# Score matmuls of the front layers issued over the four row groups in turn, with new written orders

## The edit

In both score steps the loop over the row groups becomes the innermost one. Before, all eight (or four) matmuls of one row group came one after another; now each matmul on row group 0 is followed by its like on groups 1, 2 and 3. The four signals move to the last matmul on each bank, so they come one after another at the end of the step. Instructions, operands and waits at the head of the step are the same.

```
-                    for g in range(4):
-                        rows = slice(32 * g, 32 * g + 32)
-                        for c in range(DC):
-                            for m in range(4):
-                                u, b = divmod(m, 2)
+                    for c in range(DC):
+                        for m in range(4):
+                            u, b = divmod(m, 2)
+                            for g in range(4):
+                                rows = slice(32 * g, 32 * g + 32)
                                 last = nc.tensor.matmul(group[g][b * SEQ:(b + 1) * SEQ, u * JOB + c * P:u * JOB + (c + 1) * P],
                                                         qT[s][rows, u, c, b * SEQ:(b + 1) * SEQ], kT[s][rows, c, :, m * SEQ:(m + 1) * SEQ],
                                                         start=True, stop=True)
-                        last.then_inc(filled[4 + g], 1)
+                                if (c, m) == (DC - 1, 3):
+                                    last.then_inc(filled[4 + g], 1)
```

`resampler_scores` is changed alike (c, then b, then g). Besides, the orders of PE, DVE, ACT and SP are written anew for the front layers; POOL's is the same. Every step is still there; many stand some places earlier or later. The first and a later line of PE's table:

```
-xt0:0 kk0:0 ct:0 qq0:0 vv0:0 ct:1 ss0:0 kk1:0 xt0:1 xt0:2 kk0:1 qq0:1 vv0:1 ct:2 kk0:2 ss0:1 qq0:2 kk1:1 tp00:0 tp01:0
+xt0:0 kk0:0 ct:0 qq0:0 vv0:0 ss0:0 kk1:0 ct:1 xt0:1 kk0:1 qq0:1 xt0:2 vv0:1 kk0:2 ss0:1 ct:2 kk1:1 qq0:2 tp00:0 tp01:0
...
-qq0:6 at10:4 tp12:4 tp13:4 dn3:3 at11:4 kk0:6 ta1:4 vv0:6 tp10:5 ct:7 tp11:5 yy1:4 at10:5 tp12:5 tp13:5 ss0:6 xt2:4
+qq0:6 at10:4 tp12:4 tp13:4 dn3:3 at11:4 kk0:6 ta1:4 vv0:6 tp10:5 ct:7 tp11:5 yy1:4 at10:5 ss0:6 kk1:6 xt2:4 up0:4
```

More of the change, by code:

```diff
@@ new lines @@
+tp02:0 tp03:0 vv0:2 at00:0 at01:0 vv1:0 ss0:2 ta0:0 kk1:2 yy0:0 tp00:1 tp01:1 tp02:1 tp03:1 at00:1 at01:1 xt1:0 vv1:1
+ta0:1 qq1:0 yy0:1 ss1:0 tp00:2 tp01:2 xt1:1 at00:2 qq1:1 tp02:2 tp03:2 ss1:1 at01:2 vv1:2 tp10:0 ta0:2 tp11:0 tp12:0
+yy0:2 at10:0 tp13:0 at11:0 tp10:1 tp11:1 ta1:0 yy1:0 xt1:2 at10:1 tp12:1 qq1:2 tp13:1 ct:3 ss1:2 xt2:0 at11:1 up0:0
+up1:0 up2:0 up3:0 dn0:0 dn1:0 ta1:1 dn2:0 ct:4 dn3:0 xt0:3 tp10:2 yy1:1 kk0:3 qq0:3 tp11:2 tp12:2 tp13:2 at10:2 xt2:1
+ss0:3 kk1:3 up0:1 up1:1 up2:1 up3:1 dn0:1 dn1:1 at11:2 dn2:1 ta1:2 dn3:1 xt0:4 tp00:3 yy1:2 tp01:3 kk0:4 tp02:3 tp03:3
@@ new lines @@
+qq0:4 ct:5 vv0:3 xt2:2 ss0:4 at00:3 at01:3 up0:2 ta0:3 up1:2 up2:2 up3:2 dn0:2 dn1:2 kk1:4 dn2:2 xt0:5 dn3:2 qq0:5
+kk0:5 yy0:3 ss0:5 kk1:5 vv1:3 xt1:3 tp00:4 tp01:4 vv0:4 qq1:3 at00:4 tp02:4 tp03:4 vv0:5 ss1:3 at01:4 vv1:4 ta0:4
+tp00:5 tp01:5 tp02:5 tp03:5 at00:5 yy0:4 at01:5 vv1:5 ta0:5 tp10:3 tp11:3 yy0:5 at10:3 tp12:3 tp13:3 xt1:4 at11:3
+ta1:3 qq1:4 yy1:3 xt1:5 ss1:4 ct:6 qq1:5 xt2:3 up0:3 up1:3 up2:3 up3:3 dn0:3 dn1:3 ss1:5 xt0:6 dn2:3 tp10:4 tp11:4
+qq0:6 at10:4 tp12:4 tp13:4 dn3:3 at11:4 kk0:6 ta1:4 vv0:6 tp10:5 ct:7 tp11:5 yy1:4 at10:5 ss0:6 kk1:6 xt2:4 up0:4
@@ new lines @@
+up1:4 up2:4 up3:4 dn0:4 dn1:4 tp12:5 dn2:4 tp13:5 tp00:6 xt0:7 at11:5 tp01:6 tp02:6 tp03:6 ta1:5 at00:6 at01:6 dn3:4
+ta0:6 qq0:7 yy1:5 kk0:7 yy0:6 Lt:8 ss0:7 xt2:5 vv1:6 up0:5 up1:5 xt1:6 up2:5 up3:5 dn0:5 dn1:5 qq1:6 tp00:7 tp01:7
+tp02:7 tp03:7 kk1:7 ss1:6 dn2:5 dn3:5 Ct:8 vv0:7 Kk:8 Vv1:8 tp10:6 tp11:6 Qq:8 at00:7 at01:7 Ss0:8 at10:6 ta0:7 vv1:7
+tp12:6 tp13:6 yy0:7 Ss1:8 at11:6 Vv0:8 ta1:6 Tp00:8 yy1:6 xt1:7 Tp01:8 Tp02:8 Tp03:8 Ct:9 qq1:7 Lt:9 At0:8 ss1:7 xt2:6
+Vv1:9 up0:6 Qq:9 up1:6 up2:6 up3:6 dn0:6 dn1:6 Tp10:8 Tp11:8 Tp12:8 Tp13:8 dn2:6 At1:8 dn3:6 Ta:8 tp10:7 tp11:7 Kk:9
@@ new lines @@
+mk03:3 sh0:3 sj00:3 sj01:3 no11:2 yo:1 re1:2 pt01:3 la2:2 ke0:4 pt03:3 lb2:2 ce:5 la0:5 lb0:5 mk00:4 no00:3 mk01:4
+no01:3 mk02:4 mk03:4 sh0:4 sj00:4 sj01:4 ke1:4 yo:2 ke0:5 re0:3 la1:3 mk00:5 mk01:5 lb1:3 ke1:5 mk02:5 mk03:5 pt01:4
+sh0:5 no00:4 sj00:5 pt03:4 sj01:5 mk10:3 no01:4 mk11:3 mk12:3 mk13:3 pt01:5 sh1:3 re0:4 pt03:5 no00:5 sj10:3 no01:5
+sj11:3 pt11:3 la1:4 re0:5 lb1:4 no10:3 pt13:3 la1:5 no11:3 lb1:5 re1:3 la2:3 mk10:4 ce:6 lb2:3 mk11:4 la0:6 mk12:4
+mk13:4 lb0:6 sh1:4 sj10:4 sj11:4 mk10:5 mk11:5 mk12:5 mk13:5 pt11:4 sh1:5 pt13:4 no10:4 yo:3 no11:4 sj10:5 sj11:5
@@ L1091, in step @@
                         takes(4 + g, f"Ss{u}:{j:x}")
-                    for g in range(4):
-                        rows = slice(32 * g, 32 * g + 32)
-                        for c in range(DC):
-                            for b in range(PER_TILE):
-                                m = 2 * u + b
+                    for c in range(DC):
+                        for b in range(PER_TILE):
+                            m = 2 * u + b
+                            for g in range(4):
+                                rows = slice(32 * g, 32 * g + 32)
                                 last = nc.tensor.matmul(group[g][b * SEQ:(b + 1) * SEQ, c * JOB:(c + 1) * JOB],
@@ L1099, in step @@
                                                         start=True, stop=True)
-                        last.then_inc(filled[4 + g], 1)
+                                if (c, b) == (DC - 1, PER_TILE - 1):
+                                    last.then_inc(filled[4 + g], 1)
                 return step
```

118 lines of the change are left out of this document (50 added, 68 removed).

## The computation

```
def attention(q, k, v, mask):
    scores = jnp.einsum('bhqd,bhkd->bhqk', q, k) / jnp.sqrt(jnp.float32(HD))
    scores = scores * mask - 10000.0 * (1.0 - mask)
    probs = jax.nn.softmax(scores, axis=-1)
    return jnp.einsum('bhqk,bhkd->bhqd', probs, v)
```

## The kernel as it stood

| | |
|---|---|
| median of 3 runs | 2377.77 us |
| lowest and highest | 2377.41 and 2378.65 us |
| the profiled execution | 2378.71 us |
| its span in the trace | 2376.1 us |
| PE busy | 2221.2 us (93%) |
| DVE busy | 1237.2 us (52%) |
| ACT busy | 948.1 us (40%) |

### Profiler output for the unedited kernel

How to read it: one execution, slowest core, us unless ns; L and a number is a source line. 1 busy time by engine, 2 the same in 40 slices (tenths; PEclk the granted TensorE clock), 3 DMA queues, 4 the chain that set the end, 5 groups by cost and what they waited for, 6 DMA issues and landing times. The chain is left out here.

```text
span 2376.1 us, 41148 instructions
## 1 busy us (share of the span) xinstructions
PE 2221.2 (93%) x15874; PEld 1763.4 (74%) x15874; DVE 1237.2 (52%) x2696; ACT 948.1 (40%) x2585; POOL 317.3 (13%) x626
## 2 busy tenths in 40 slices
PE   7899999999979999999999899999999979879975
PEld 6788888788866777777777577777777766656754
DVE  7867767576633333333333233333333317797786
ACT  3344444545523333333333233333333334444442
POOL 2111111010100000000000000000000014332330
PEclk9899999999989999999999999999999989889987
DMA  6000000020005000000000300000000010000000
GB/s 238 9 24 16 22 25 20 16 99 10 10 26 215 14 10 4 13 13 13 13 0 5 80 14 0 13 13 13 13 0 13 5 32 1 10 10 6 9 1 14
DMA packets 60087, 62.96 MB, mean 26 GB/s; under 512 B 16000, under 2 KB 57024, under 8 KB 58304
## 3 DMA queue, kind: packets, MB, share of 16 engines
q1 hardware_dynamic: 59968, 61.29, 7.9%
HBM read 50.79 MB, written 10.49 MB: 26 GB/s over the span
## 5 line engine op out<-in xcount | busy, mean ns | idle before, releaser
L1421 ACT ACTIVATE l2a_exps<-l2a_ps_s,l2a_shift 128x65 f32<-128x65 f32 x512 | 154.4, 314 | 299.6 <-DVE l2a_shift L1481 299.6
L1410 ACT ACTIVATE l2a_qT<-l2a_ps_q,cols 128x256 f32<-128x256 f32 x256 | 107.5, 471 | 393.0 <-PE l2a_ps_q L1555 393.0
L1607 PE MATMUL l2a_ps_y<-shared,l2a_oT 128*128 128x256 f32 x1024 | 242.4, 380 | 1.1 <-ACT l2a_oT L1427 1.1
L1469 DVE TENSOR_SCALAR l2a_kT<-l2a_ps_k,cols 128x256 f32<-128x256 f32 x256 | 112.1, 479 | 194.8 <-PE l2a_ps_k L1555 193.7
L1607 PEld LDWEIGHTS l2a_ps_y<-shared,l2a_oT 128*128 128x128 f32 x1024 | 184.6, 190 | 21.3 <-ACT l2a_oT L1427 1.5
L1495 DVE COPY l2a_pT<-l2a_ps_p 64x256 f32<-64x256 f32 x256 | 107.9, 421 | 122.4 <-PE l2a_ps_p L1586 120.7
L1477 DVE TENSOR_REDUCE l2a_row_max<-l2a_ps_s 128x4 f32<-128x260 f32 x128 | 54.9, 429 | 191.7 <-PE l2a_ps_s L1578 191.7
L1596 PE MATMUL l2a_ps_o<-l2a_pT,l2a_v 128*128 128x128 f32 x1024 | 148.1, 288 | 0.0
L1384 POOL TENSOR_TENSOR l2a_learned<-l2a_exps,l2a_inv_sum 128x4 f32<-128x4 f32 x128 | 26.1, 204 | 871.9 <-DVE l2a_probs L1488 871.9
L1596 PEld LDWEIGHTS l2a_ps_o<-l2a_pT,l2a_v 128*128 128x128 f32 x1024 | 124.0, 191 | 8.8
L1555 PEld LDWEIGHTS l2a_ps_k<-l2a_cT,shared 128*128 128x128 f32 x512 | 97.9, 191 | 38.3 <-issue 27.8
(11 more groups left out here) (265 smaller groups left out, 4366.9 us busy)
## 6 DMA issues: line engine op xcount, KB each, us to landing
f_c_tile<-in_ctx SPq DMA_DIRECT2D x16, 256.0 KB, 4.1
between<-f_final SPq DMA_DIRECT2D x16, 256.0 KB, 2.1
l2a_c_tile<-in_ctx SPq DMA_DIRECT2D x16, 256.0 KB, 2.7
shared<-in_l_wo SPq DMA_DIRECT2D x2, 2048.0 KB, 17.9
inside<-l2a_y_out SPq DMA_DIRECT2D x16, 256.0 KB, 2.2
f_x_tile<-in_x SPq DMA_DIRECT2D x8, 256.0 KB, 5.4
shared<-in_l_w SPq DMA_DIRECT2D x2, 1024.0 KB, 10.7
l_mlp_w<-in_l_mlp_w SPq DMA_DIRECT2D x2, 1024.0 KB, 10.9
```

The lines of the kernel that those rows point to most:

```text
L1410: last = nc.scalar.activation(qT[:, n, :], ps_q[:, n * ROUND:(n + 1) * ROUND], ACT.Identity, bias=col(f"l2_bq{a + 1}", 2 * p + n), scale=1.0)
L1421: nc.scalar.activation(exps[:, m, :], ps_s[:, m * KEYS:(m + 1) * KEYS], ACT.Exp, bias=shift[:, m:m + 1], scale=scale, accum_out=row_sum[:, ...
L1469: last = nc.vector.tensor_scalar(kT[:, n, :, 0:SEQ], ps_k[:, n * ROUND:(n + 1) * ROUND].rearrange("d (m k) -> d m k", k=SEQ), col(f"l2_bk{ ...
L1607: nc.tensor.matmul(ps_y[:, u * DIM:(u + 1) * DIM], oT[:, n, u].rearrange("d b q -> d (b q)"), wo[:, 2 * p + n, :], start=(p == 0 and n == ...
```

## Measured

Faster: a run takes 0.66% less time than it did.

The changed kernel takes 2360.56 us in the median of six runs (2356.43 to 2362.86), the kernel before 2377.59 beside it (2370.87 to 2378.65). The ratio is 0.9934, with a 95% interval of 0.9920 to 0.9949: 0.66% faster, 17.0 us between the medians. The forecast was 2362.2, so the total is right to 1.6 us. The experiments show that this is partly luck: the loop is worth 16 to 22 us with the old orders, where I had 15.6 in the sum, and the new orders, which I took at nothing, cost 4 to 7 us.

What follows compares the result with a forecast made beforehand. PE was taken to bound most of the front layers and everything behind them. Full stages 12.9, filling stage 2.0 and the stage from 210.30 us 0.7 sum to 15.6 us: 2377.8 - 15.6 = 2362.2 us, range 2352 to 2374.

Steps and rivals of the forecast that it cites:

- The step, 1.43 us saved: Decoder score step: row groups running together cut it from 2.52 to 1.09 us, in each of 16 steps.
- The full stages, nine steps whole: Stages from 110.70 and 251.90 us, where PE is full or nearly: nine steps' saving arrives whole, 12.9 us.
- The stage from 210 us, 0.7 for two steps: Stage from 210.30 to 251.90 us: two score steps could bring 0 to 2.9 us; 0.7 taken.
- The filling stage, 2.0: From 18.79 to 110.70 us, while the pipeline fills: five steps could bring 0 to 7.2 us; 2.0 taken.
- The new orders, 0: Rewritten orders of steps in the front layers: no net gain or loss, 6 us either way.
- The rival "slower": Filling stage and turn from decoder to resampler: new orders make PE wait for inputs; 2384 us and more, chance 0.08.
- The clock, 0 with 3.4 either way: Half-clock stretches in the front: 3.4 us could come back or be lost; 0 taken.
- The rival at 2369: DVE takes over wherever it is dense, so only six steps keep their saving, 8.6 us; chance 0.12.
- The full gain's 22.9 us: Rival: the filling stage and the next keep their savings too, or orders and clock help as much; 2355 us, chance 0.17.
- The front end at 688 us: Sign in the profile after: the front layers end at about 688 us instead of 704.
- the 40 that I had named as the sign of trouble: PE's idle in the front above 40 us, with the step at 1.1 us, would point to DVE or the orders.

Runs made afterwards that it cites:

- e1: Changed kernel with the five order tables of the kernel before, so the new loop alone: 2355.66 us, ratio 0.9906 to the kernel before.
- e11: Changed kernel with the old loop in three score steps only, the cross-attention scores of jobs 3, 4 and 5: 2356.63 us in one run.
- e9: Changed kernel with old orders up to job 2's cross-attention scores and again from job 6's scores on, new between: 2355.26 us, ratio 0.9916.
- e4: Changed kernel with old orders of PE, DVE and ACT ahead of job 2's cross-attention scores, new ones behind: 2353.88 us, ratio 0.9908.
- e2: Kernel before with the new order tables and its old loop, so the new orders alone: 2386.54 us, ratio 1.0039.
- e5: Changed kernel with the decoder's score step issuing two row groups at a time instead of four: 2364.46 us, ratio 0.9951.
- e8: Changed kernel with score matmuls issued twice in the four decoder steps of the stage behind the filling stage: 2362.99 us in one run.

## Afterwards

### Why the prediction was right, and where it was only lucky

- **The step, 1.43 us saved.** Right in mechanism and nearly in size: 1.38, since the successor comes at 1.14 and not at 1.09 us. The equal end for equal columns on each row group nearly held (L1097 was the right neighbour). What it left out is that 64 records pass and not 32, which is the likely source of the 0.05; no run has the one without the other. By the 60 cycles of the Trainium skill, TensorEngine Tiling (Array Packing), Instruction Overhead, I had estimated 1.6 us for 64 records of 25 ns; the trace has 14.7 ns for each on average, and eight of them start within 0.05 us, so it disagrees.
- **The full stages, nine steps whole.** B gave 5.1 of 5.7 in the kernel after, and 4.1 with the old orders (e1), where PE idles 1.9 us in it and not 0.8. D gave 0.1 to 0.2 of 4.3 in the kernel after, but 3.0 in e1. I took the three steps whole; with the old orders 1.0 us of them went into a wait for DVE behind `ss0:7` that the kernel before doesn't have. Of the rest, 1.1 us is the eight transposes that the new orders do in D, and the other part is the new orders' waits, which were not in the sum.
- **The stage from 210 us, 0.7 for two steps.** Too small. By the cut of C the forecast is 2.1, and 9.2 came. e11 prices the three steps at 3.9 to 4.1, whole. Two half-clock stretches, 6.8 us, went, which is about 3.4 back, 1.1 us of transposes went to D, and PE's idle fell by 1.1. The wait for ACT, 1.40 us, that "would grow by what is saved" didn't: it is 1.11 us at 245.39 in the kernel after, and idle in the stage was 6.5 us before and 5.4 after.
- **The filling stage, 2.0.** The loop gives 2.1 to 4.9 with the old orders (e1, e9, e4; the least with the most time at half clock) and 3.5 to 6.8 with the new (e2 against the six traces), inside the bounds of 0 to 7.2, and more than 2.0 in the main. PE's wait of 5.52 us is still 5.52 us in the kernel after (at 102.37), as argued. The stage is 2.5 and 4.4 us longer than before in the two traces of the changed kernel all the same, for the orders.
- **The new orders, 0.** This is the step that failed. Measured alone: 9.3 us slower with the old loop, 4 to 7 with the new. The bound of 6 us either way, from one longest wait, was about large enough with the new loop; the value was not right. I argued from the one wait that goes, 0.88 us; it went, and 0.67 and 1.11 came behind it, and in the filling stage PE's idle is 18.7 to 19.9 us where it is 16.0 to 17.1 with the old orders. The rival "slower" described the mechanism and the place (the filling stage) for a larger cost than came: it wanted four waits of 5.52 us, and what came is worth about one.
- **The clock, 0 with 3.4 either way.** C and E have 10.3 us less at half clock, about 5 us back; A has 6.8 more, about 3.4 lost. The same code differs by as much from run to run: the second trace of the kernel after has none in E, the first 10.2 us.
- **DVE.** Not the new bound of a full stage: busy 70.7 of 96.4 in B and 74.4 of 94.9 in D, though single waits of PE for DVE came (0.67 and 0.81 us in D). The rival at 2369 is out. The full gain's 22.9 us is near what the loop alone does by time, 20.1 to 22.3, but up to 6 us of that is the clock, which this rival had named only as help.
- **The total.** The loop's share was put up to 7 us too low (1 if the clock is reckoned out), the orders' cost 4 to 7 too low, and the clock gave back what was left open. That the errors cancel to 1.6 us is luck. The front end at 688 us is inside 686.6 to 691.8 of two traces of the same code, and the idle of 37.5 us is just under the 40 that I had named as the sign of trouble. It was a sign.

### What to carry to other kernels

When matmuls use only some rows of the array, write the loop over row groups innermost: groups written one after another run mostly alone. Price a table of orders apart from the edit that it comes with, by running each alone; here the new table lost in waits a quarter or more of what the edit brings. In a stage where the engines wait for one another by turns, read the gain from which wait ends last, and don't expect all busy time taken from one engine to shorten it: of 6.9 us of PE's work taken out of A, 3 to 4 came back as idle. When kernels with different orders are put beside each other by stage, check that each stage holds the same work; here eight transposes crossed a cut and made 1.1 us of gain in one stage and of loss in the next. Compare time at half clock before you credit a gain to an edit.

### What the runs showed of the hardware

- In this step the four row groups hold work back separately, and TensorE went past a group's waiting matmuls when six of its sixteen records had not started, with one group at a time (before) and with two (e5): eight matmuls in a row on each group delay the next group by 0.50 us, where their starts take 0.82 us. Fully interleaved, 64 float32 records of 128 columns start within 0.94 us, the first eight within 0.05 us.
- The clock makes the same code differ. The part behind the front, the same in all kernels, took 1665.5 to 1672.1 us, with 102.9 to 119.9 us at half clock. The least and the most go together, though in between they don't strictly (1668.8 us with 116.5 in e1, 1668.9 with 106.5 in the kernel after). Those 6.6 us are larger than most single terms here, so a term of 2 or 3 us can be read in a stage of the trace, but not in one execution's time.
- The half-clock stretches of the front lasted 3.4, 6.8, 10.2 or 13.7 us, and in stage C they stood at the same pieces of work in the two kernels with the old loop, though their orders differ. Slow steps there didn't bring them in the one trace of e11. In the one trace of e8, with 3.55 us more of small matmuls in B, there was one in B, 0.9 us behind the end of a wait of 2.06 us.
